# The last expert's weight merge moved from ahead of the expert stage into its first tiles

**Profile.** How to read it: one execution, slowest core, us unless ns; L and a number is a source line. 1 busy time by engine, 2 the same in 40 slices (tenths; PEclk the granted TensorE clock), 3 DMA queues, 4 the chain that set the end, 5 groups by cost and what they waited for, 6 DMA issues and landing times.

```text
span 353.6 us, 6389 instructions
## 1 busy us (share of the span) xinstructions
PE 315.6 (89%) x1712; PEld 198.0 (56%) x1712; DVE 246.6 (70%) x564; ACT 150.0 (42%) x300; POOL 218.7 (62%) x224
## 2 busy tenths in 40 slices
PE   6499979799999999966899999979999999999960
PEld 3279847466666676621464655545665566555540
DVE  2727948777777786788947886657887758676750
ACT  1345064455757646343123453334434334333540
POOL 3616656868889686466354356677765657666361
PEclk9968959899999999985669999999999999999996
DMA  7999584998556456991047799999999899999862
GB/s 210 317 360 319 189 307 145 372 313 261 181 182 214 139 166 181 404 356 74 3 103 150 124 146 160 127 181 173 197 194 151 121 179 139 197 136 156 125 86 30
DMA packets 80873, 66.91 MB, mean 189 GB/s; under 512 B 64008, under 2 KB 72216, under 8 KB 79896
## 3 DMA queue, kind: packets, MB, share of 16 engines
q1 hardware_dynamic: 71160, 49.32, 55.7%
q0 software_dynamic: 8768, 14.42, 22.1%
q10 hardware_dynamic: 912, 2.77, 2.3%
HBM read 42.35 MB, written 12.12 MB: 154 GB/s over the span
## 4 chain that ended last, share of the span: by engine, by line
PE 56%; DMA 16%; DVE 11%; issue 6%; ACT 3%; POOL 3%; POOLq 2%; SPq 1%; ACTq 0%; DVEq 0%
PE bank L1600 16%; PE bank L1383 10%; DMA region<-region 8%; PE pair L1410 5%; PE pair L1621 4%; PE bank L1374 3%; PE bank L1621 3%; DMA region<-in_path_tab,region 3%; PE bank L1362 3%; DMA out_rows<-region 2%; POOLq L571 2%; DMA region<-lora_d 2%; PE bank L1478 2%; DVE region L891 1%; PE pair L1582 1%
## 5 line engine op out<-in xcount | busy, mean ns | idle before, releaser
L1600 PE MATMUL bank<-w_hi,region 128*128 x312 | 99.0, 380 | 0.0
L584 POOL DMA_INDIRECT out_rows<-region x39 | 64.4, 1651 | 50.9 <-ACT region L771 28.4
L476 POOL TENSOR_TENSOR w_lo<-region,w_hi 128x512 f16<-128x512 f32 x48 | 56.7, 1184 | 18.1 <-ACT w_hi L632 17.9
L1600 PE MATMUL bank<-w_lo,region 128*128 x156 | 59.3, 380 | 0.0
L565 POOL DMA_INDIRECT region<-u_rows,region x39 | 40.1, 1027 | 18.9 <-issue 16.2
L1383 PE MATMUL bank<-region 128*128 128x256 f32 x192 | 49.5, 396 | 0.0
L1600 PEld LDWEIGHTS bank<-w_hi,region 128*128 128x128 f16 x312 | 30.6, 98 | 33.7 <-issue 1.0
L1275 DVE TENSOR_TENSOR region<-region 128x512 f16<-128x512 f32 x39 | 27.0, 692 | 27.9 <-ACT region L761 27.6
L632 ACT CAST w_hi<-region 128x512 f16<-128x512 f32 x48 | 29.7, 619 | 38.1 <-DVE region L891 38.0
L761 ACT CAST region<-region 128x512 f16<-128x512 f32 x39 | 24.1, 618 | 48.7 <-DVE region L1271 25.5
L891 DVE SCALAR_TENSOR_TENSOR region<-region,bank 128x512 f32<-128x512 f32 x48 | 32.7, 682 | 14.7 <-PE bank L1367 9.0
(11 more groups left out here) (205 smaller groups left out, 503.0 us busy)
## 6 DMA issues: line engine op xcount, KB each, us to landing
region<-in_W1T SPq DMA_DIRECT2D x8, 512.0 KB, 3.9
region<-in_W3T SPq DMA_DIRECT2D x8, 512.0 KB, 4.6
region<-in_W2T SPq DMA_DIRECT2D x8, 512.0 KB, 4.5
region<-in_biases SPq DMA_DIRECT2D x3, 1280.0 KB, 9.1
u_rows<-region SPq DMA_DIRECT2D x8, 256.0 KB, 4.3
region<-in_int_W SPq DMA_DIRECT2D x2, 768.0 KB, 7.5
region<-in_xT SPq DMA_DIRECT2D x1, 1536.0 KB, 9.0
region<-in_x_tok SPq DMA_DIRECT2D x1, 1280.0 KB, 6.1
```

The costliest lines, as they stand in the source:

```text
L476: pool.tensor_tensor(w_lo[:, e * WE + h * HALF:e * WE + (h + 1) * HALF], w_full[h % 3], w_hi[:, e * WE + h * HALF:e * WE + (h + 1) * HALF] ...
L584: pool.indirect_dma_start(out, bass.IndirectOffsetOnAxis(ap=slot_rows[:, 1, i:i + 1], axis=0), gated_rows(i), None, compute_op=ALU.add).th ...
L1600: last = pe.matmul(bank_[:, :], rowsT[q][:, (part_ + c) * P:(part_ + c + 1) * P], w_[:, ds(at + (w + c * H), H)], start=(n == 0), stop=(n ...
```

**Old kernel.**

| what | value |
|---|---|
| median of 3 runs | 363.0 us (353.75, 363.0, 364.56) |
| profiled execution, its own time / span | 355.41 us / 353.6 us |
| granted TensorE clock, mean | 0.924 |
| busy: PE / DVE / ACT / POOL | 89% / 70% / 42% / 62% |
| chain that ended last: PE / DMA / DVE | 56% / 16% / 11% |
| PE idle before the second layer, waiting for turned rows (L1621) | 3.5 + 1.0 us |

**Task.**

```python
s = softmax(xf @ Wg.T);  w, idx = top_k(s, 2);  w = w / w.sum(-1)
h1 = xf @ W1[e].T + (xf @ A1[e].T) @ B1[e].T + b1[e]        # h3 alike, 256 -> 512
y_e = (silu(h1) * h3) @ W2[e].T + low rank + b2[e]          # 512 -> 256
out = x + sum over the two chosen experts of gate * y_e
```

**Patch.** The six merge steps of expert 7 (steps 42 to 47) leave the region before the expert stage. They are done in expert tiles 0, 2, 4, 6, 8 and 10, one each; TensorE waits for them at tile 16 (`LAST_FROM`), which no tile of expert 7 can precede. Their low-rank product goes to another PSUM bank, and buffers are laid out anew so that the staging tiles outlive the routing. `columns(1, early)` moves ahead of the last block's logits. TensorE's filling matmuls in the routing become `busy_weights` (10 and 24 of 128x128 by 512 columns of weights), where `keep_busy` had 8, 8 and 12 of 96 rows.

```diff
 # GpSimd
-            for m in range(n + 4, n + 6):
-                low_part(m)
             pool.iota(iota_sn, ...)
             u_low(b)
-            for m in range(n + 6, NSTEP):
-                low_part(m)
...
             for i in range(SLOT_TILES):
                 if i + ahead < SLOT_TILES:
                     gather_rows(i + ahead)
+                if late_step(i):
+                    low_part(late_step(i))
                 add_rows(i)
 # ScalarE
                     g_high(i)
+                    if late_step(i):
+                        high_part(late_step(i))
                 if i >= LAG:
                     gated(i - LAG)
 # VectorE
-            merge(n + 4)
-
+
+            columns(0, early)
             raw_logits(b)
-            columns(0, early)
+            columns(1, early)
             logits(b)
...
             scale_c(b)
-            merge(n + 5)
             positions(late, 2)
             finish_u(b)
...
-            merge(n + 6)
+            columns(0, late)
             dve.wait_ge(S.tiles, 1)
...
-            columns(0, late)
-            merge(n + 7)
-            columns(1, early)
-            merge(NSTEP - 2)
             columns(1, late)
-            merge(NSTEP - 1)
...
-            dve.wait_ge(S.w_lo, NSTEP)
...
                     y_of(i - LAG, 1 - v, expert_y * BE)
+                if late_step(i):
+                    merge(late_step(i))
                 if i < SLOT_TILES:
                     g_low(i, v)
 # TensorE
+            def busy_weights(bank_, count):
+                pe.wait_ge(S.w_hi, HALVES)
+                for _ in range(count):
+                    pe.matmul(bank_[:, :], w_hi[:, 0:P], w_hi[:, 0:HALF], start=True, stop=True)
...
-            keep_busy(ps_hT, 8)
-            pe.wait_ge(S.place, 6)
+            busy_weights(ps_hT, 10)
             count_before(EARLY, TILES, 2)
-            lora(NSTEP - 4)
-            keep_busy(ps_hT, 8)
-            lora(NSTEP - 3)
-            lora(NSTEP - 2)
-            lora(NSTEP - 1)
-            keep_busy(ps_hT, 12)
+            busy_weights(ps_hT, 24)
...
-            pe.wait_ge(S.w_lo, E * HALVES)
+            pe.wait_ge(S.w_lo, EARLY_STEPS)
             for i in range(SLOT_TILES + LAG):
+                if i == LAST_FROM:
+                    pe.wait_ge(S.w_lo, NSTEP)
                 if i < SLOT_TILES:
                     first_layer(i, i // RB, i % RB, expert(i) * WE)
+                if late_step(i):
+                    lora(late_step(i))
                 if i >= LAG:
                     second_layer(...)
 # with
+        def late_step(i):
+            s = EARLY_STEPS + i // 2
+            if i % 2 == 0 and s < NSTEP:
+                return s
```

More of the change, by code:

```diff
@@ L46 @@
 OWN = 3
+LAST_FROM = T // P
 EARLY = TILES - KB
@@ L56 @@
 NSTEP = E * HALVES
+EARLY_STEPS = NSTEP - HALVES
 BEHIND = 4
@@ L152, in build @@
         u_split = part(KB * D, F16).rearrange("p (k n) -> p k n", k=KB)
-        w_stage = [part(2 * HALF) for _ in range(3)]
-        w_full = [part(HALF) for _ in range(3)]
-        lora_k = part(LORA // 2, F16)
         h_st, h_mv = part(KB * 6), part(KB * 2).rearrange("p (k n) -> p k n", k=KB)
@@ L169, in build @@
         aw_sb = part(6)
+        w_stage_at = at[0]
+        w_stage = [part(2 * HALF) for _ in range(3)]
+        w_full = [part(HALF) for _ in range(3)]
+        lora_k = part(LORA // 2, F16)
         cond_end = at[0]
@@ L224, in build @@
         rowsT = [part(D, F16) for _ in range(RB)]
+        h1_at = at[0]
         h1_sb = [part(H) for _ in range(2)]
@@ L228, in build @@
         g_sb = [part(H) for _ in range(2)]
+        g_split_at = at[0]
         g_split = [part(H, F16) for _ in range(2)]
@@ L234, in build @@
         tile_words = part(WORDS, I32)
+        add_after = part(SLOT_TILES * 2, I32).rearrange("p (i n) -> p i n", n=2)
+        main_end = at[0]
+        assert main_end <= w_stage_at
+        at[0] = h1_at
+        in_tile = part(NC_ * SLOT_TILES // 2, F16).rearrange("p (s n) -> p s n", s=SLOT_TILES)
+        tile_val = part(NC_ * 3 * SLOT_TILES // 2, F16).rearrange("p (v s n) -> p v s n", v=3, s=SLOT_TILES)
+        gate_v = part(2 * SLOT_TILES).rearrange("p (v s) -> p v s", v=2)
+        empty = part(SLOT_TILES)
         start_of = part(NC_ * E).rearrange("p (n e) -> p n e", e=E)
@@ L238, in build @@
         slot_tile_f = part(NC_ // 2, F16)
-        tiles_f = part(E)
         tri_f = part(E * E).rearrange("p (a b) -> p a b", a=E)
@@ L249, in build @@
         add_after_i = part(SLOT_TILES * 2, I32).rearrange("p (i n) -> p i n", n=2)
-        add_after = part(SLOT_TILES * 2, I32).rearrange("p (i n) -> p i n", n=2)
         den = part(TILES)
@@ L254, in build @@
         gate_h = part(K * TILES // 2, F16).rearrange("p (k j) -> p k j", k=K)
[L255 to L262, removed]
+        assert at[0] <= g_split_at
+        at[0] = 0
         g_turned = [part(H, F16) for _ in range(RB)]
-        main_end = max(main_end, at[0])
+        assert at[0] <= biases_at
         assert max(cond_end, main_end) <= REGION, (cond_end, main_end)
@@ L275, in build @@
         ps_y = bank[6:8]
+        ps_lora_last = bank[5]
         ps_first = bank[4][:, :].bitcast(F16)
@@ L291, in before_plain, with lora_bank @@
                 engine.sem_inc(S.passed, 1)
+        def lora_bank(n):
+            return ps_lora if n < EARLY_STEPS else ps_lora_last
+        def late_step(i):
+            s = EARLY_STEPS + i // 2
+            if i % 2 == 0 and s < NSTEP:
+                return s
         def gated_rows(i):
@@ L743, in _ @@
             variance(b)
-            high_part(n + 4)
             act.wait_ge(S.gap, 1)
             act.activation(e2, gap, ACT.Exp).then_inc(S.e2, 1)
-            high_part(n + 5)
             u_high(b)
-            for m in range(n + 6, NSTEP):
-                high_part(m)
             def silu_of(i):
@@ L891, in merge @@
                 dve.scalar_tensor_tensor(w_full[h % 3], w_stage[h // 2][:, (h % 2) * HALF:(h % 2 + 1) * HALF],
-                                         WSCALE, ps_lora[:, :], mul, add).then_inc(S.w_sum, 1)
+                                         WSCALE, lora_bank(n)[:, :], mul, add).then_inc(S.w_sum, 1)
             def networks_mix():
@@ L1359, in lora @@
                 after(pe, S.w_sum, n)
+                dst = lora_bank(n)
                 if h < 4:
                     a0, b0 = (h // 2) * D + (h % 2) * P, LB.start + (h // 2) * H
-                    last = pe.matmul(ps_lora[:, :], lora_k[0:3 * R, a0:a0 + P], lora_k[0:3 * R, b0:b0 + H],
+                    last = pe.matmul(dst[:, :], lora_k[0:3 * R, a0:a0 + P], lora_k[0:3 * R, b0:b0 + H],
                                      start=True, stop=True)
@@ L1366, in lora @@
                         a0, b0 = LA2.start + ((h % 2) * 2 + c) * P, LB.start + 2 * H
-                        last = pe.matmul(ps_lora[:, c * D:(c + 1) * D], lora_k[0:3 * R, a0:a0 + P],
+                        last = pe.matmul(dst[:, c * D:(c + 1) * D], lora_k[0:3 * R, a0:a0 + P],
                                          lora_k[0:3 * R, b0:b0 + D], start=True, stop=True)
@@ L1554, in block_of @@
                     layer2(b)
-                    lora(n + 4)
-                    lora(n + 5)
             block_of(1)
```

**Effect.** Change in run time: -1.1%.

| | kernel before | kernel after |
|---|---|---|
| median of 22 runs each | 359.19 us (353.75 to 365.87) | 353.77 us (349.2 to 357.39) |
| ratio, 95% interval | 1 | 0.9888 (0.9853 to 0.9924) |
| profiled execution, its own time / span | 355.41 / 353.6 us | 352.84 / 351.1 us |
| granted TensorE clock, mean | 0.924 | 0.934 |

The kernel after is faster by 1.1%, that is 4.0 us of 359.2 (2.7 to 5.3). Executions in a slower state, over 1.5% above the fastest of their kernel, are left out of the ratio, so it isn't the quotient of the medians.

The account below looks back on a forecast made before the run. Bound by VectorE's routing chain, then short matmuls, between the stages and by TensorE in the expert stage; minus 6 (routing), minus 1.5 (clock), plus 1.3 (products), plus 0.7 (turned rows) gave 5.5 us less: 357 us, range 346 to 362.

Parts of the forecast that it names:

- The tile list comes 6 us earlier.: Routing between the stages: five merges, a wait and the column build leave VectorE's chain, 6.7 us less about 0.4 overlap.
- The column build goes ahead of the logits for 0.3 us and saves 2.1 us behind them.: VectorE's routing: the 2.14 us build moves ahead of the logits, where a merge and its wait go; net 0.3 us more there.
- Denser fillers bring the clock back earlier, 1 to 2 us.: TensorE in the routing: 24 denser filling matmuls may restore full clock earlier, saving 1 to 2 us, capped by first gathered rows.
- Six low-rank products at 0.22 us, 1.3 us.: TensorE in the expert stage: six added products of 512 columns, about 1.3 us, all on the path.
- The merge ahead of the low half of g delays turned rows, 0.5 to 1 us.: VectorE in six expert tiles: the merge precedes the low half of g, so turned rows come later, 0.5 to 1 us.
- GpSimd's remainder is ready long before its scatter.: GpSimd in the expert stage: its remainder is finished well ahead of its scatter; no time was added for it.
- The path to the other side: Late merges and ScalarE's 0.6 us reach TensorE in six tiles, fillers delay row matmuls: 366 us; over 2% slower had 0.08.

**Why the prediction was right, and where its terms were not.**

It said: 357 us, 5.5 us below a base of 363.0, most likely within 2%. The kernel after took 353.77 us against a base that 22 runs put at 359.19 us; the gain is 4.0 us by the ratio (2.7 to 5.3). The forecast was right in its outcome and in the kind of its largest term; that the sum came within about one microsecond of the gain is in part luck, since errors of up to 2.3 us cancelled. **The main cause of the gain is the routing chain between the stages: the list of tiles is begun 7.75 us earlier, counted from the same sort (29.29 to 21.54 us), and the first expert tile too (39.27 to 31.54 us). The expert stage gives some 3.2 us of it back: six low-rank products at 0.41 us each, 2.5 us, and a clock that returns later at the first tile, 0.75 us in the profile without late steps.** That makes 4.5 us. The clock's part wanders: in six profiles with the new fillers it comes to 0.1 to 1.0 us against the one profile of the kernel before. With the six late steps left out altogether the kernel came to 0.980 of the kernel before, 7.1 us less (4.5 to 9.7), near 7.75 minus 0.75. The account leaves out the stalls behind the tenth second layer, 2.5 us in the one profile before and 9.2 and 5.2 us in the two after: they also were 6.7 us with no late step at all and 1.8 us with all six, and whether the change adds to them on average stays open.

- *"The tile list comes 6 us earlier."* Right in kind, 1.75 us too small. The sum counted the five merges after the logits, one wait and the column build, 6.3 us; the stretch from the last logits' sort to the tile list became 7.97 us shorter. It missed that VectorE's short instructions had run long beside GpSimd's remainders: in the kernel before an instruction on 128x4 elements took 1.01 us while GpSimd worked on one, and 0.16 us in the kernel after; another on 128x256 took 1.26 and then 0.38 us. (A third went the other way, 0.16 to 1.06 us, beside a piece that GpSimd kept.) Taking GpSimd's remainders out of the routing sped up VectorE there; these three instructions make 0.8 us of it.
- *"The column build goes ahead of the logits for 0.3 us and saves 2.1 us behind them."* The traces show 0.2 us lost ahead of the last logits' sort (14.34 to 14.56 us), but put back behind the logits the build brings the sort 1.7 us earlier, and the tile list only 0.25 us later. What balanced the build ahead of the logits was the merge of 0.69 us with its wait of 1.08 us, taken away in the same place, as forecast.
- *"Denser fillers bring the clock back earlier, 1 to 2 us."* This step failed. The clock did come back in the fillers, to full speed from 162 us (before, from 173.5 us), and fell to half again from 168.5 us, in the short routing matmuls. There was little to win in those: the 32 gate matmuls took 4.45 us before and after, mostly at half clock, and 4.45 us too in a profile where they ran mostly at full clock. Then the fill of the first tiles, from the first tile to the first second layer, took 11.5 us against 10.7 us even with no late step in it, since the clock came back 2.3 us into the first tile against 0.7 us. With fillers of the old number and height the first tile began 0.34 us later, which is within what the new ones show from profile to profile (first tile at 31.52 to 32.41 us), so no worth of theirs is shown.
- *"Six low-rank products at 0.22 us, 1.3 us."* Right that they are on the path, wrong in size: 0.41 us each, 2.5 us. The matmul of 48 rows stands 0.31 us behind the last expert matmul and the next 0.32 us behind it, where expert matmuls stand 0.22 us apart. The price was taken from the columns alone.
- *"The merge ahead of the low half of g delays turned rows, 0.5 to 1 us."* Not seen in four of six profiles with all late merges: from the first to the tenth second layer they ran without a stall, and the steps cost their 0.41 us and at most 0.1 us more. The one with the old fillers lost 4.2 us there and the one with GpSimd's remainder computed twice 2.6 us; the kernel before, which has no late step, lost 2.5 us in the same place.
- *"GpSimd's remainder is ready long before its scatter."* Beside the point. What matters is whether GpSimd keeps up with TensorE, which needs 8.2 us for two tiles: with one remainder in them GpSimd needs 7.7 us where it waits for nobody, so it just fits. With the remainder computed twice it needed 9.6 us, TensorE waited 13.4 us for turned rows in all, and the kernel took 361.71 us against 351.01 us beside it. What the single remainder costs stays open: left out, the ratio was 0.9782 (0.9714 to 0.985) against 0.9888 (0.9853 to 0.9924), which would be 3.8 us between the central values, but the marks up to the tenth second layer are the same within 0.5 us, and the stalls behind it vary from 1.8 to 9.2 us between profiles of kernels that have it and were 6.7 us in the one with no late step.

By this account the errors cancelled but for one microsecond (5.5 us forecast, 4.5 us by the account): the routing 1.7 us better than summed, the clock 2.3 us worse (a gain of 1.5 became a loss of 0.75), the low-rank products 1.2 us worse, the delay of g 0.7 us better. The path to the other side was priced at 366 us; by its own terms, 6 us gained and 9.8 us lost from 363.0, it is 366.8 us. Its late merges and casts didn't reach TensorE in each tile, while its fillers that run into the row matmuls were seen: 24 of them took 8.13 us in one profile and the row matmuls began 0.87 us later than in the kernel after.

**What to carry to other kernels.**

Work that is moved off a serial chain into a full stage is paid there at the spacing it causes on the bounding engine, not at its column count; read the spacing of such an instruction between its neighbours in an existing trace. Look also at the engine that is second: a loop of gathers and scatter-adds on an engine that was busy 63% of the span had room for one piece of 1.1 us in every other tile (7.7 of 8.2 us) and none for a second one (9.6 us), since its issue time and the gaps between its instructions are not in the busy share. And put marks in both traces from a common point ahead of the change before comparing: here 1.8 of 9.6 us were there before the change acted.

**What the runs showed of the hardware.**

VectorE and GpSimd hold each other up in both directions. In the kernel before:

```profile
161.42 1.09 POOL L476 TENSOR_TENSOR w_lo<-region,w_hi 128x512 f16<-128x512 f32 x1 [3.56 <-ACT w_hi L632]
161.52 1.01 DVE L1097 SCALAR_TENSOR_TENSOR region<-region 128x4 f16<-128x4 f32 x1
...
170.93 1.09 POOL L476 TENSOR_TENSOR w_lo<-region,w_hi 128x512 f16<-128x512 f32 x1 [0.30 <-ACT w_hi L632]
171.04 1.26 DVE L1189 TENSOR_TENSOR region<-region 128x256 f32<-128x256 f32 x1
```

VectorE's instruction on four elements a partition ends at 162.53 us, 0.02 us behind GpSimd's (162.51); it takes 0.16 us when GpSimd is idle. The other way round, in the kernel after, GpSimd's power on two elements a partition took 2.43 us, from 153.50 to 155.93 us, while VectorE's column build ran from 153.37 to 155.39 us; with that build moved away it took 0.69 us.

The Trainium skill, page "SBUF — State Buffer", section "Summary: rules for kernel authors", states that a VectorE instruction with two SBUF inputs and a GpSimd instruction that reads SBUF exclude each other, the second to issue waiting until the first is done. By that rule the traces agree: 162.53 against 162.51 us above.

The weight load of the low-rank product was not done ahead of its matmul, as those of the expert matmuls are. Loads of the kernel after around the first product, whose matmul starts at 177.06 us between expert matmuls at 176.75 and 177.38 us:

```profile
176.54 0.10 PEld L1605 LDWEIGHTS bank<-w_hi,region 128*128 128x128 f16 x1
177.06 0.09 PEld L1375 LDWEIGHTS pair<-region 48*128 48x128 f16 x1 [0.42 <-issue]
177.38 0.10 PEld L1605 LDWEIGHTS bank<-w_hi,region 128*128 128x128 f16 x1 [0.23 <-issue]
177.39 0.10 PEld L1605 LDWEIGHTS bank<-w_lo,region 128*128 128x128 f16 x1
```

The load for 176.75 us starts 0.2 us ahead of its matmul; the product's own starts with it, and so does the one for 177.38 us. In the waits of the kernel after:

```profile
PEld pair L1375 <- issue: 1.7, 4, 0.4
...
PEld pair L1380 <- issue: 0.8, 2, 0.4
```

All six products show such a gap, 0.4 us at the longest. Three things set the products apart from their neighbours: 48 rows instead of 128, another PSUM bank, and semaphores to wait for; which of them it is was not tried.
